# A fused attention and ternary feed-forward layer: the first group's values behind its scores in half-query pieces, and the low-rank product in four steps

**Profile.** One profiled execution on the slowest core, in us unless ns is written; L12 is line 12 of the kernel. 1 busy time (PEld: TensorE's weight loads), 2 busy tenths in 40 slices (PEclk: granted clock), 3 DMA queues, 4 the chain that ended last, 5 costly groups with the idle time before them and its releaser, 6 DMA issues.

```text
span 87.3 us, 1604 instructions; the slowest of 8 cores (86.5 to 87.3 us)
## 1 busy us (share of the span) xinstructions
PE 77.3 (89%) x631; PEld 27.9 (32%) x632; DVE 42.2 (48%) x123; ACT 71.0 (81%) x84; POOL 23.9 (27%) x40
## 2 busy tenths in 40 slices
PE   2995894999999878999999998899899989999970
PEld 1331332122222111211431311211354344668960
DVE  4268899999969700303075200030166045558460
ACT  4946705989999999998989999999999999707530
POOL 5919209990002999960000000000000000000030
PEclk9999999999999999999999999999999999999999
DMA  0766100001988989610000000000000000000003
GB/s 0 232 107 132 38 0 11 0 8 20 109 199 129 123 181 158 145 29 4 0 0 0 0 0 8 0 0 0 0 0 8 0 0 0 8 0 0 0 0 120
DMA packets 3898, 3.85 MB, mean 44 GB/s; under 512 B 1184, under 2 KB 2736, under 8 KB 3888
## 3 DMA queue, kind: packets, MB, share of 16 engines
q1 hardware_dynamic: 3744, 3.45, 21.3%
q10 hardware_dynamic: 144, 0.26, 0.8%
HBM read 1.09 MB, written 0.26 MB: 16 GB/s over the span
## 4 chain that ended last, share of the span: by engine, by line
PE 45%; ACT 40%; DMA 5%; DVE 4%; issue 2%; DVEq 0%; ACTq 0%
ACT E L447 37%; PE psum L593 17%; PE psum L513 9%; PE psum L576 5%; DMA X<-in_x 5%; PE psum L636 4%; PE psum L639 4%; ACT XN L435 2%; DVE bn L758 2%; PE psum L614 1%; PE psum L611 1%; PE psum L632 1%; DVE XT L838 1%; ACT squares L440 1%; PE psum L600 1%
## 5 line engine op out<-in xcount | busy, mean ns | idle before, releaser
L447 ACT ACTIVATE E<-psum 128x1024 f32<-128x1024 f32 (+2 forms) x64 | 57.9, 1033 | 1.7 <-PE psum L513 0.7
L593 PE MATMUL psum<-E,V 128*32 128x512 f32 (+1 forms) x320 | 33.9, 516 | 0.2 <-ACT E L447 0.2
L576 PE MATMUL psum<-QT,KT 64*128 64x512 bf16 (+1 forms) x128 | 14.7, 326 | 2.8 <-ACT E L447 2.8
L419 POOL TENSOR_TENSOR y<-projected,X 128x256 f32<-128x256 f32 x1 | 0.7, 726 | 45.1 <-ACT projected L465 45.1
L593 PEld LDWEIGHTS psum<-E,V 128*32 128x32 f32 x320 | 7.2, 108 | 15.0 <-issue 7.5
L576 PEld LDWEIGHTS psum<-QT,KT 64*128 64x128 bf16 x128 | 4.3, 94 | 21.6 <-ACT E L447 20.5
L513 PE MATMUL psum<-Q_with_shift,K 32*128 32x512 f32 x56 | 8.0, 639 | 0.4 <-ACT E L447 0.4
L474 PE MATMUL psum<-warm 128*128 128x512 bf16 x18 | 6.8, 530 | 1.6 <-DVE warm L750 1.5
L966 DVE COPY o_sb<-psum 128x256 f32<-128x256 f32 (+1 forms) x3 | 1.5, 514 | 9.0 <-PE psum L593 9.0
L1029 DVE COPY W<-psum 128x512 f32<-128x512 f32 x2 | 1.4, 692 | 9.2 <-PE psum L625 9.2
L414 POOL TENSOR_TENSOR w_above<-w_above,w_below 128x512 f32<-128x512 f32 x2 | 2.9, 1464 | 8.4 <-DVE w_below L958 8.4
(11 more groups left out here) (122 smaller groups left out, 82.9 us busy)
## 6 DMA issues: line engine op xcount, KB each, us to landing
KT<-KS SPq DMA_DIRECT2D x6, 256.0 KB, 4.7
QT<-QS SPq DMA_DIRECT2D x6, 128.0 KB, 4.4
X<-in_x ACTq DMA_DIRECT2D x1, 256.0 KB, 4.4
X<-in_x SPq DMA_DIRECT2D x1, 256.0 KB, 4.3
w_fc<-in_L_ffn_w_fc SPq DMA_DIRECT2D x1, 256.0 KB, 4.0
w_proj<-in_L_ffn_w_proj SPq DMA_DIRECT2D x1, 256.0 KB, 5.4
out<-y SPq DMA_DIRECT2D x2, 128.0 KB, 1.7
u_sb<-in_L_ffn_u SPq DMA_DIRECT2D x1, 32.0 KB, 4.4
```

What stands on the lines that cost most here:

```text
L447: nc.scalar.activation(E[:, at:at + banks, :].rearrange("p k n -> p (k n)"), psum[:, HALF * first:HALF * (first + banks)], ACT.Exp, bias=s ...
L576: last = nc.tensor.matmul(bank(unit_bank(n) + bk)[:, width * i:width * (i + 1)], KT[rows, x, P * jt:P * (jt + 1)], QT[rows, x, P * tiles[0 ...
L593: last = nc.tensor.matmul(o_bank[VW * h:VW * (h + 1), columns], V[:, jt, HG * g + h, :], E[:, at, width * i:width * (i + 1)], start=start, ...
```

**Old kernel.**

- time, median of 3 runs: 89.06 us (88.94 to 89.14)
- the profiled execution's own time: 89.05 us
- span of the profiled core: 87.3 us (8 cores: 86.5 to 87.3)
- TensorE (PE) busy: 77.3 us, 89%
- ScalarE (ACT) busy: 71.0 us, 81%
- VectorE (DVE) busy: 42.2 us, 48%
- GpSimd (POOL) busy: 23.9 us, 27%
- the exps of line 447, 128x1024 and other shapes, x64: 57.9 us
- granted TensorE clock: 1.0 on all cores

**Computes.**

```
x = x + attention(layernorm(x))          # x: (4, 1024, 128) f32, 16 heads of 8 channels
    q = x * rotation; k = x * entangle; v = x
    out = softmax(q k^T / sqrt(8)) v
x = x + ffn(layernorm(x))                # hidden 512, rank 16
    bitlinear(x, w) = x @ (ternary(w) * scale).T
    h = bitlinear(x, w_fc) + gate * (x @ v.T @ fast_b.T @ u.T)
    bitlinear(relu(h) ** 2, w_proj)
```

**Patch.** The values of the first group are multiplied in pieces: the first tile whole, each later tile in two halves of 256 queries. The list BEHIND_TILE says how many pieces follow each tile's scores; one more follows the first unit's scores, two the next units' scores, two come in unit 1 and one in unit 3. E grows from 12 banks to 20. The moves of KT and QT are issued in another order (two KT instead of three ahead of the first QT), GpSimd copies the values of groups 1 to 3 after QS is made, and the low-rank product is gate * fast_b v first and then u times that, in four steps at units 7, 9, 11 and 13.

```diff
--- before.py
+++ after.py
@@ -36,7 +36,6 @@
 HALF = 512
 BANKS = 2
 BUFFERS = 3
-SLOTS = 6
 ROWS = P // 2
 PLACES_OF_CHANNEL = ROWS // D
 
@@ -52,6 +51,7 @@
 EPS = 1e-5
 SHIFT_LIMIT = 40.0
 FETCH_BLOCK = 256
+LOW_RANK_PARTS = [slice(0, HC // 2), slice(HC // 2, HC)]
 
 
 ALL = range(OT)
@@ -80,7 +80,7 @@
 
 
 FIRST_RING, RING = 7, BANKS * BUFFERS
-E_BANKS = BANKS * SLOTS
+E_BANKS = 20
 
 
 def first_banks(jt):
@@ -124,7 +124,14 @@
 
 
 OUT_AT = [33, 41]
-LOW_RANK_AT = [3, 7, 11]
+LOW_RANK_AT = [7, 9, 11, 13]
+
+
+
+PIECES = [(0, None)] + [(jt, half) for jt in range(1, TILES) for half in range(QN)]
+BEHIND_TILE = [0, 1, 1, 2, 1, 2, 2]
+BEHIND_FIRST_UNIT, BEHIND_RING = 1, 2
+BEHIND_UNIT = {1: 2, 3: 1}
 W_AT = [17, 25]
 FFN_T_AT = 43
 FFN_H_AT = 45
@@ -219,8 +226,8 @@
         ws, wh, wnh = (sb(n, [P, HC + 1]) for n in ("ws", "wh", "wnh"))
         u_sb = sb("u_sb", [P, HC, RANK])
         v_sb = sb("v_sb", [RANK, C])
-        fb_sb = sb("fb_sb", [RANK, RANK])
-        uT, ufbT = sb("uT", [RANK, HID]), sb("u_fast_b_transposed", [RANK, HID])
+        fbT = sb("fast_b_transposed", [RANK, RANK])
+        uT, fbv = sb("uT", [RANK, HID]), sb("fast_b_v", [RANK, C])
         gate_c = sb("gate_c", [RANK, 1])
         low_rank = sb("low_rank", [P, HC, C])
         wsum = sb("w_fc_sums", [P, HC])
@@ -328,7 +335,7 @@
             load_rows(sp, 0)
             for column, src in ((rot_c, rot), (ent_c, ent)):
                 sp.dma_start(column[:, :], src.rearrange("h (d o) -> (h d) o", o=1)).then_inc(s_wr, 16)
-            sp.dma_start(fb_sb[:, :], fast_b).then_inc(s_fbu, 16)
+            sp.dma_start(fbT[:, :], fast_b.rearrange("a b -> b a"), allow_slow_non_contiguous=True).then_inc(s_fbu, 16)
             sp.dma_start(u_sb[:, :, :], u_in.rearrange("(t p) r -> p t r", p=P)).then_inc(s_fbu, 16)
             sp.dma_start(v_sb[:, :], v_in).then_inc(s_lw, 16)
             sp.dma_start(gate_c[:, :], gate.rearrange("(a b) -> a b", a=1).to_broadcast([RANK, 1])).then_inc(s_lw, 16)
@@ -342,10 +349,10 @@
 
             sp.wait_ge(s_preset, 2)
             sp.wait_ge(s_ks, 1)
-            move(KT, KS, range(0, GP + 1))
+            move(KT, KS, range(0, GP))
             sp.wait_ge(s_qs, 1)
             move(QT, QS, range(0, GP))
-            move(KT, KS, range(GP + 1, 2 * GP))
+            move(KT, KS, range(GP, 2 * GP))
             move(QT, QS, range(GP, 2 * GP))
             move(KT, KS, range(2 * GP, PAIRS))
             move(QT, QS, range(2 * GP, PAIRS))
@@ -399,7 +406,9 @@
                     last = nc.gpsimd.tensor_copy(V[:, :, HG * g:HG * (g + 1), :][:, :, slots, at:at + D], channels)
                 last.then_inc(s_v[g], 1)
 
-            for g in range(GROUPS):
+            values(0)
+            pool.wait_ge(s_qs, 1)
+            for g in range(1, GROUPS):
                 values(g)
             nc.gpsimd.tensor_tensor(out=centred[:, :, :], in0=X[:, 0:OT, :], in1=mv[:, 0:OT, 0:1].to_broadcast([P, OT, C]),
                                     op=ALU.subtract).then_inc(s_centred, 1)
@@ -578,10 +587,13 @@
                                                 start=True, stop=True, tile_position=(rows.start, 0))
                 last.then_inc(s_S, 1)
 
-            def pv(G, jt):
+            def pv(G, jt, half=None):
 
                 width, (g, tiles) = width_of(G), OUTPUTS[G]
                 columns = slice(P * tiles[0], P * tiles[0] + width)
+                of_unit = slice(0, width) if half is None else slice(QW * half, QW * (half + 1))
+                if half is not None:
+                    columns = of_unit
                 if jt == 0 and G <= GROUPS - 1:
                     pe.wait_ge(s_v[g], 1)
                 start, stop = jt == 0 and G in FIRST_OUTPUTS, jt == TILES - 1 and G in [last for _, _, last in RESULTS]
@@ -591,9 +603,18 @@
                 for h in range(HG):
                     _, at, i = PLACES[G, jt, h]
                     last = nc.tensor.matmul(o_bank[VW * h:VW * (h + 1), columns], V[:, jt, HG * g + h, :],
-                                            E[:, at, width * i:width * (i + 1)],
+                                            E[:, at, width * i + of_unit.start:width * i + of_unit.stop],
                                             start=start, stop=stop, tile_position=(0, VW * h))
-                last.then_inc(s_pv, 1)
+                if half != 0:
+                    last.then_inc(s_pv, 1)
+
+            pieces = iter(PIECES)
+
+            def first_values(count):
+                for _ in range(count):
+                    jt, half = next(pieces)
+                    pe.wait_ge(s_E, FIRST_EXPS[jt + 1])
+                    pv(0, jt, half)
 
             def transpose_output(r, ps):
                 for t in range(len(RESULTS[r][1])):
@@ -608,10 +629,10 @@
                         last = nc.tensor.transpose(aux_ps[0:RANK, P * c:P * (c + 1)], u_sb[:, c, :], ident[:, :])
                 elif i == 1:
                     pe.wait_ge(s_lw, 32)
-                    last = nc.tensor.matmul(aux_ps[0:RANK, :], fb_sb[:, :], uT[:, :], start=True, stop=True)
+                    last = nc.tensor.matmul(aux_ps[0:RANK, 0:C], fbT[:, :], v_sb[:, :], start=True, stop=True)
                 else:
-                    for c in range(HC):
-                        last = nc.tensor.matmul(aux_ps[:, P * c:P * (c + 1)], ufbT[:, P * c:P * (c + 1)], v_sb[:, :],
+                    for c in range(HC)[LOW_RANK_PARTS[i - 2]]:
+                        last = nc.tensor.matmul(aux_ps[:, P * c:P * (c + 1)], uT[:, P * c:P * (c + 1)], fbv[:, :],
                                                 start=True, stop=True)
                 last.then_inc(s_lt, 1)
 
@@ -681,14 +702,15 @@
                 if jt + 1 == OT:
                     pe.wait_ge(s_k0, 3)
                 score_quad(jt + 1, Q0S).then_inc(s_S, 1)
-                pe.wait_ge(s_E, FIRST_EXPS[jt + 1])
-                pv(0, jt)
-
+                first_values(BEHIND_TILE[jt])
+
+            pe.wait_ge(s_E, FIRST_EXPS[TILES - 1])
             score(0)
+            first_values(BEHIND_FIRST_UNIT)
             pe.wait_ge(s_E, FIRST_EXPS[TILES])
             for ahead in range(1, BUFFERS):
                 score(ahead)
-            pv(0, TILES - 1)
+            first_values(BEHIND_RING)
 
             ahead = BUFFERS
             for n, (G, jt, _) in enumerate(UNITS):
@@ -697,6 +719,7 @@
                     while ahead < len(UNITS) and ahead <= n + BUFFERS:
                         score(ahead)
                         ahead += 1
+                    first_values(BEHIND_UNIT.get(n, 0))
                     other_work(n)
                     if width_of(G) == QW:
                         pv(G, jt - 1)
@@ -998,13 +1021,15 @@
                 nc.vector.tensor_copy(uT[:, :], aux_ps[0:RANK, :]).then_inc(s_lr, 1)
                 dve.wait_ge(s_lw, 32)
                 dve.wait_ge(s_lt, 2)
-                nc.vector.tensor_scalar(ufbT[:, :], aux_ps[0:RANK, :], gate_c[:, 0:1], None, ALU.mult).then_inc(s_lr, 1)
-                dve.wait_ge(s_lt, 3)
-                nc.vector.tensor_copy(low_rank[:, :, :].rearrange("p t c -> p (t c)"), aux_ps).then_inc(s_lr, 1)
+                nc.vector.tensor_scalar(fbv[:, :], aux_ps[0:RANK, 0:C], gate_c[:, 0:1], None, ALU.mult).then_inc(s_lr, 1)
+                for i, part in enumerate(LOW_RANK_PARTS):
+                    dve.wait_ge(s_lt, 3 + i)
+                    nc.vector.tensor_copy(low_rank[:, part, :].rearrange("p t c -> p (t c)"),
+                                          aux_ps[:, C * part.start:C * part.stop]).then_inc(s_lr, 1)
 
             def centre_weights():
                 dve.wait_ge(s_tern, 1)
-                dve.wait_ge(s_lr, 3)
+                dve.wait_ge(s_lr, 2 + len(LOW_RANK_PARTS))
                 wc = Chain(dve, c_centre)
 
                 wc.link(nc.vector.tensor_tensor(out=wfc[:, :, :], in0=wfc[:, :, :], in1=low_rank[:, :, :], op=ALU.add))
```

**Predicted.** ScalarE's exps were taken as the limit: waits of 0.7 + 0.6 = 1.3 us could go, less some 0.4 us for returned values, so 89.06 - 0.9 = 88.16 us; predicted 88.15 us, range 87.65 to 88.75.

**After the run.** Run time went down by 1.1%.

| | before | after |
|---|---|---|
| time, median of 8 runs | 89.10 us (88.94 to 89.87) | 88.23 us (87.99 to 88.60) |
| ratio | | 0.9887 (95% interval 0.9859 to 0.9915) |
| span of the profiled core | 87.3 us | 86.4 us |
| first exp starts | 14.18 us | 14.09 us |
| the exps' waits between the first and the last exp | 1.33 us | 0.42 us |

The last three rows add up to the span. The same sum holds on every core of every kernel of this study: the rest is 71.7 to 72.1 us each time, so what the exps wait is what the kernels differ by. Some executions, of whatever kernel, have cores at a lower granted clock that take longer: the times and ratios of this document are of the others, and the mean spans given with the experiments are over all cores at a granted clock of 0.99 or more.

The account below looks back on a forecast made before the run.

Parts of the forecast that it names:

- ScalarE is the limit, and the waits of its exps are what there is to win: Attention loop from the first exp: exps waited 0.7 us for first-group scores, 0.6 us later; about 1.3 us can go.
- Deferring the first group's values takes its waits away, 0.7 us: First group: one tile's values, about 1.0 us, stand ahead of the next scores; deferred in halves, the 0.7 us goes.
- A shorter low-rank product takes most of the other 0.6 us: Later units: second step 0.96 to about 0.24 us, last step's 1.08 us cut into two of 0.54; most waits go.
- The returned values make 0.4 us of new waits: Units 1 and 3: about 1.5 us of values return, only about 0.2 us an iteration to catch up; some 0.4 us stalls.
- The wait for QT, 0.84 us, goes: Before group one's first score: TensorE sat 0.84 us until QT landed; one KT move less ahead should remove it.
- The other side: Units 1 to 13: returned halves with twice the weight loads cost some 0.4 us net, 89.5 us; slower given 0.07.

**Why the prediction was right, and which of its steps did not hold.**

The forecast was 88.15 us (87.65 to 88.75), by 1.3 us of ScalarE's waits that could go less 0.4 us that the deferred values would give back. The median is 88.23 us against 89.10 us before. That the total came out so close is in part luck: the wins of the two stages do not add up by themselves, and the 0.4 us of loss has another cause than the one given. The main cause of the gain: the exps' waits for scores fell from 1.33 to 0.42 us, 0.91 us, and the span from 87.3 to 86.4 us. It takes two parts of the change together. With the values deferred but the low-rank product of before, the waits are again 1.33 us and the kernel takes 89.18 us; with the new low-rank product but the values in place they are 1.11 us, and the mean span of a core is 0.24 us less than before, against 0.87 us less for the whole change.

**ScalarE is the limit, and the waits of its exps are what there is to win.** Right. Its exps are busy for 57.9 us before and 57.8 after, and on every core of all kernels tried the span is the start of the first exp, plus the exps' waits, plus 71.7 to 72.1 us. The page ScalarE: Activation LUTs of the Trainium skill (section Step-by-step: what each stage is for) states 0.833 ns an element of a lane for any function; the trace agrees: the exps before took 597 ns on average at 512 elements and 1445 ns at 1536 elements, (1445 - 597) / 1024 = 0.83 ns. By that rule too no part of this change could make an exp cheaper, as their shapes stayed as they were.

**Deferring the first group's values takes its waits away, 0.7 us.** Right as to where: 0.72 us became none. Wrong as a term of a sum. With the deferred values alone the 0.72 us came back in full further on. The exps waited 0.70 us at 37.5 us, behind the three returned pieces and the low-rank step at unit 3. In all they waited 1.33 us, as before, on six of the eight cores, and 1.74 us on two, where QT landed too late. The kernel took 89.42 us, 0.4% more than before. TensorE had the same work to do by 45 us, and its chain of work ran without a break up to the last stall. The term is worth 0.7 us only once that work is smaller or later.

**A shorter low-rank product takes most of the other 0.6 us.** The direction held and the sizes were too hopeful: the second step took 0.32 us (0.24 forecast, 0.96 before) and the halves of the last 0.64 us each (0.54 forecast), so the product became 0.44 us shorter (2.58 to 2.14 us) and not 0.72 us. Those waits fell only from 0.61 to 0.42 us. What the new product really did was to let the first group's gain through. Undoing it alone costs 0.91 us of waits and 0.95 us of time. Place and size of the steps share this: the old product at units 7, 9 and 13 instead of 3, 7 and 11 waited 0.87 us in place of 1.33 and took 88.73 us, and the new product put back at units 3, 7 and 11 waited 1.05 us and took 88.82 us, 0.70 us of it behind unit 3. So by the order in which they are counted, the place is worth 0.46 us, or with the halves of the last step 0.63 us. The forecast spoke of the size alone and not of the place. The place counts because unit 3 is also where deferred values return: before the change, with a step there and nothing returning, no exp waited behind it, and with values returning and no step there none did either.

**The returned values make 0.4 us of new waits.** The number held by luck (0.42 us are left); its cause did not hold. The returned values took 1.31 us (1.5 forecast). With the values in place and nothing returning, the exps still waited 0.39 us behind the same two low-rank steps, at 44.7 and 46.9 us. These waits belong to the low-rank steps at units 9 to 13: a pair of units with such a half step is 0.54 + 0.64 + 1.00 = 2.18 us of TensorE against 1.84 us of exps. A pair without one is 0.54 + 0.99 = 1.53 us, so 0.31 us an iteration is free to catch up with, not the 0.2 us of the forecast, and over units 1 to 5 this and the scores made ahead cover what returns.

**The wait for QT, 0.84 us, goes.** There was no such wait. The row that the forecast read is one of weight loads, which stood idle while the values ran as products from 28.94 us for 1.07 us; the first score of group one followed at 29.94 us. With the new moves and the values in place, so with QT earlier, the same load still stood idle for 0.84 us and nothing was named as its releaser:

```profile
29.73 0.10 PEld L585 LDWEIGHTS psum<-QT,KT 64*128 64x128 bf16 x2 [0.84 <-issue]
```

The late QT only comes to count once the values are deferred, as TensorE then reaches this score at 28.7 us. Even so it bought next to nothing: with the moves and copies as before TensorE waited 0.61 us for QT and the kernel took 88.22 us. TensorE had that much slack ahead of the first unit's scores on five cores; on three the late QT reached the exps (0.2 to 0.6 us).

**The other side** put the loss down to twice the weight loads and returned values beyond what was won. The returned values with the long product at unit 3 took 89.18 us, as long as before, and 89.42 us with the old order of the moves as well, so they can eat the whole gain; the weight loads are not seen to count: TensorE's products with values are busy for 34.0 us against 33.9 us.

What stays open: what the halves of the last low-rank step are worth. They make that step longer (1.28 us in place of 1.08 us), and no run has the new product with a whole last step at the later units. The sizes of the single parts rest on the waits and the mean spans, as the intervals of the ratios reach 0.3 to 0.5% to each side, as much as a part is worth.

**What to carry to other kernels.**

In this kernel, with two engines busy for eight to nine tenths, a wait removed early was only moved as long as the feeding engine's work up to the next stall did not fall; add up that engine's work stage by stage, and compare it with the consumer's time for the same stage, before two waits are put in one sum. Place side work away from the iterations where deferred work comes back, and hold the length of one piece against what the ring of buffers covers: a step of 1.08 us made an exp wait 0.35 us even when TensorE had caught up just before it. Read idle time of the weight loads beside the products' own row before calling it a wait. Undo parts singly and do them singly: here the deferred values alone made the kernel slower, and in company they were worth 0.69 of the 0.91 us.

**What the runs showed of the hardware that was not expected.**

VectorE and GpSimd slow each other in some instructions. With GpSimd's subtraction beside them, VectorE's three bf16 copies in KS took 742 ns each; with GpSimd idle, 419 ns. By form, the kernel with GpSimd's copies and the moves as before, and then the whole change:

```profile
L896 DVE COPY KS<-KS 128x1024 bf16<-128x1024 bf16 x3 | 2.1, 742 | 0.0
```

```profile
L898 DVE COPY KS<-KS 128x1024 bf16<-128x1024 bf16 x3 | 1.1, 419 | 0.0
```

GpSimd's own subtraction took 2.01 us beside VectorE and 1.04 us once it was behind QS, its value copies of 128x256 766 ns against 414 ns. The first move of KT was issued at 18.89 us in place of 20.06 us. Not every instruction beside GpSimd was slowed: VectorE's cast of XR into KS, beside the value copies, took 694 ns, and 695 ns with GpSimd idle. The page SBUF — State Buffer of the Trainium skill (section Who interferes with whom) states that a VectorE copy in a 2-port mode and a GpSimd instruction take the same pair of ports, which one holds for a whole instruction while the other stands still; the trace agrees in that the bf16 copies and GpSimd's instructions each took 1.8 to 1.9 times as long. It cost no time at the end that these runs can tell, as what it delayed had slack.
